# Projection halves in a fixed-point attention, a longer lag in a feed-forward, and value products moved between two stages

### What is the reference?

```python
# layer 0, attention
q, k, v = fix(split(x @ w_qkv.T))
p = fix(softmax(fix(q @ k.T * 0.125)))
x += fix(fix(p @ v) @ w_proj.T + b_proj)
# layer 0, feed-forward
h = q8(interp(q8(x @ w1 + b1)))       # 33 breakpoints of GELU
x += q8(h @ w2 + b2)
# layer 2, lag attention: for every lag 0..31 and head of 16 channels
inner[lag]  = gelu(a[t] + pos[lag] + b[t - lag]);  harm[lag] = gelu(ad[t] + bd[t - lag])
logit[lag]  = inner[lag] @ w_bond - 5 * (1 + tanh(harm[lag] @ w_damage / 2)) + mask
weights     = softmax(logit over lags)
val         = x @ w_val + b_val                    # the products that move
x          += (weights over windows of val) @ w_cproj + b_cproj
```

### What was edited?

1. Fixed-point attention: the matrix engine takes three single tiles (half pairs) per slot, two ahead of the value weighing and one at the slot's end; the other engines take 1, 2, 1, 2 pairs by turns and no longer 2, 1, 2, 1.
2. Feed-forward: the second product is three pairs behind the first, and a finished tile is added to the residual one step later.
3. Lag attention: the value products, and their bias as a one-row product, are made in `windows` behind quad 5 of each group, in the two banks that held the damages; ScalarE copies them to SBUF behind the group's last GELU. The next group's first quad waits for that copy. In `windows_out` ScalarE spreads the kept values into `V32`; PE and DVE lose their value work there.

```diff
@@ attention_fixed_point
-    FIRST = (0, 2, 3, 5, 6)
+    FIRST = (0, 1, 3, 4, 6)
+        def halves_of(v):
+            p, s = v // GS + 1, v % GS
+            return [divmod(2 * PAIRS * p + i, 2) for i in range(3 * s, 3 * s + 3)] if p < PHASES else []
@@ PE: pair(n) becomes half(n, r), of one tile
+            def half(n, r):
+                if n >= 2 and r == 0:
+                    pe.wait_ge(k.moved, n - 1)
...
+                if r == 1:
+                    mm.then_inc(k.filled, 1)
-                for n in todo[:1]:
-                    pair(n)
+                for n, r in todo[:2]:
+                    half(n, r)
...
-                for n in todo[1:]:
-                    pair(n)
+                for n, r in todo[2:]:
+                    half(n, r)
@@ ffn_piecewise
-    LAG = 2
+    LAG = 3
@@ DVE
+                if t >= 1:
+                    dve.wait_ge(k.shifted, t)
...
-                if n > PP and n % PP == LAG + 1:
-                    output(n // PP - 1)
+                if n >= 2 * PP and n % PP == 0:
+                    output(n // PP - 2)
@@ windows, PE
+            def values(g):
+                pe.wait_ge(k.signed, 2 * g + 1)
+                for s in range(GS):
+                    b, half = g * GS + s, k.ps[2 + s // 2][0:S, s % 2 * D:(s % 2 + 1) * D]
+                    for c in range(KC):
+                        nc.tensor.matmul(half, k.XN[:, c, b * S:(b + 1) * S], P["val"][:, c, :], start=(c == 0), stop=False)
+                    mm = nc.tensor.matmul(half, k.ONES[0:1, 0:S], k.A2VB[0:1, :], start=False, stop=True)
+                mm.then_inc(k.val_summed, 1)
...
                 if g:
                     pe.wait_ge(k.combined, 2 * g - 1)
+                    pe.wait_ge(k.val_kept, g)
                 opened(0)
...
                 for j in range(4, QUADS):
                     quad(g, j)
+                    if j == 5:
+                        values(g)
@@ windows, ACT, behind the 32 lags of a group
+                act.wait_ge(k.val_summed, g + 1)
+                nc.scalar.activation(k.VALS[g].rearrange("p (r c) -> p r c", r=2), k.PS[0:S, 2:4, :], ACT.Copy).then_inc(k.val_kept, 1)
@@ windows_out: PE loses values(b), DVE its wait for it and the two adds into V32
-                if v % 2 == 0 and unit(v + 2):
-                    values(v // 2 + 1)
@@ windows_out, ACT, ahead of the copy of the transposed weights
+                b = v // 2 + 1
+                if v % 2 == 0 and b < B:
+                    if b >= RING:
+                        act.wait_ge(k.weighted, 2 * (b - RING) + 2)
+                    v32 = V32[:, b % RING].rearrange("p (a e) w -> p a e w", e=2)
+                    got = k.VALS[b // GS][:, b % GS * D:(b % GS + 1) * D].rearrange("p (a e w) -> p a e w", e=2, w=DH3)
+                    for e in range(2):
+                        done = nc.scalar.activation(v32[:, :, e, DH3 * e:DH3 * e + DH3], got[:, :, e, :], ACT.Copy)
+                    done.then_inc(k.values, 1)
```

More of the change, by code:

```diff
@@ L389, in _ @@
         def _(pe):
-            def pair(n):
+            def half(n, r):
                 p, i = n // PAIRS, n % PAIRS
                 g, h = p // 2, p % 2
-                if n >= 2:
+                if n >= 2 and r == 0:
                     pe.wait_ge(k.moved, n - 1)
[L395 to L401, removed]
+                kind, j = (2, 2 * (i - 4) + r) if i >= 4 else (r, i)
+                at = kind * INNER + h * 512 + j * 128
+                for c in range(KC):
+                    mm = nc.tensor.matmul(lin[n % 2][:, r, 0:GT], k.WQKV[:, c, at:at + 128], k.XN[:, c, g * GT:(g + 1) * GT],
+                                          start=(c == 0), stop=(c == KC - 1))
+                if r == 1:
+                    mm.then_inc(k.filled, 1)
             def scores(v):
@@ L466, in _ @@
             for v in SLOTS:
-                todo = pairs_of(v)
+                todo = halves_of(v)
                 if unit(v):
                     scores(v)
-                for n in todo[:1]:
-                    pair(n)
+                for n, r in todo[:2]:
+                    half(n, r)
                 if unit(v - 4):
@@ L2060, in windows_out @@
         OT = sb("wo_out_t", [128, 2, KC, GT])
-        Tr, PV, val, proj = [k.PS[:, 0:2], k.PS[:, 2:4]], k.ps[4:6], k.ps[6], k.ps[7]
+        Tr, PV, proj = [k.PS[:, 0:2], k.PS[:, 2:4]], k.ps[4:6], k.ps[7]
         def unit(v):
@@ L2090, in _ @@
         def _(pe):
[L2091 to L2097, removed]
             def turn(v):
@@ L2142, in _ @@
         def _(act):
+            act.wait_ge(k.padded, 1)
             for v in SLOTS:
+                b = v // 2 + 1
[7 more added lines that the diff above has]
+                    done.then_inc(k.values, 1)
                 if unit(v):
@@ L2160, in _ @@
         def _(dve):
-            def pairs(ap):
-                return ap.rearrange("p (a e w) -> p a e w", e=2, w=DH3)
             def normalise(b):
@@ L2173, in normalise @@
                 done.then_inc(k.multiplied, 1)
-            dve.wait_ge(k.padded, 1)
             for v in SLOTS:
@@ L2178, in _ @@
                 if v % 2 == 0 and b < B:
[L2179 to L2186, removed]
                     normalise(b)
@@ L2456 @@
              "expert_w0 expert_w1 expert_w2 expert_w3 expert_w4 expert_w5 row_tile0 row_tile1 row_tile2 row_out0 row_out1 row_out2 "
-             "v_rounded v_split relued proj_moved proj_clipped paired marked inverse rows_kept "
+             "v_rounded v_split relued proj_moved proj_clipped paired val_summed val_kept marked inverse rows_kept "
              "returned0 returned1 returned2 returned3 returned4").split()
@@ L2517, in tower @@
         k.ZEROS = k.WB[0:S, 4096:4096 + (S + LAGS) * HEADS]
+        k.VALS = [k.WB[0:S, g * 1024:(g + 1) * 1024] for g in range(6)] + [k.WA[0:S, g * 1024:(g + 1) * 1024] for g in (6, 7)]
         k.F2W1 = k.WA[:, 0:2048].rearrange("p (k n) -> p k n", k=KC)
@@ L2546, in tower @@
          k.row_tile0, k.row_tile1, k.row_tile2, k.row_out0, k.row_out1, k.row_out2,
-         k.v_rounded, k.v_split, k.relued, k.proj_moved, k.proj_clipped, k.paired, k.marked, k.inverse, k.rows_kept,
+         k.v_rounded, k.v_split, k.relued, k.proj_moved, k.proj_clipped, k.paired, k.val_summed, k.val_kept, k.marked, k.inverse, k.rows_kept,
          k.returned0, k.returned1, k.returned2, k.returned3, k.returned4) = steps_own = [sem(n) for n in STEP_SEMS]
```

### What does the profiler show before the change?

One profiled execution on the slowest core, in us unless ns is written; L12 is line 12 of the kernel. 1 busy time (PEld: TensorE's weight loads), 2 busy tenths in 40 slices (PEclk: granted clock), 3 DMA queues, 4 the chain that ended last, 5 costly groups with the idle time before them and its releaser, 6 DMA issues. The chain is left out here.

```text
span 2538.2 us, 47883 instructions
## 1 busy us (share of the span) xinstructions
PE 2152.7 (85%) x18803; PEld 1615.7 (64%) x18803; DVE 1643.2 (65%) x3113; ACT 1247.6 (49%) x2358; POOL 679.9 (27%) x532
## 2 busy tenths in 40 slices
PE   8899899868889999986999777777599997899856
PEld 6677777644458888865988455555377543577544
DVE  1777777648956656654222459999867774799632
ACT  2666776633345545532222358888634411355423
POOL 0677667410000000001333110101000000588534
PEclk9999999879989999987999789989779899799878
DMA  6000000045000000015888400000032000000057
GB/s 221 1 1 2 1 2 1 1 138 154 1 1 1 2 2 2 2 52 189 312 312 301 148 1 10 10 18 10 26 82 59 2 4 1 1 2 2 1 210 240
DMA packets 58633, 160.14 MB, mean 63 GB/s; under 512 B 9274, under 2 KB 37180, under 8 KB 52780
## 3 DMA queue, kind: packets, MB, share of 16 engines
q1 hardware_dynamic: 52268, 140.30, 16.9%
q0 software_dynamic: 6144, 16.79, 1.9%
HBM read 124.98 MB, written 32.08 MB: 62 GB/s over the span
## 5 line engine op out<-in xcount | busy, mean ns | idle before, releaser
L172 POOL TENSOR_TENSOR normed_x<-ln_centred,ln_rstd 128x832 f32<-128x832 f32 x27 | 52.9, 1965 | 1034.8 <-ACT ln_rstd L164 1034.7
L318 PE MATMUL banks<-normed_x,weights_a 128*128 128x260 f32 x768 | 209.2, 398 | 3.6 <-PEq L214 3.6
L1930 ACT ACTIVATE w_inner<-w_inner 128x1040 f32<-128x1040 f32 (+31 forms) x256 | 207.2, 868 | 8.3 <-DVE w_inner L2008 4.6
L399 PE MATMUL banks<-normed_x,weights_a 128*128 128x260 f32 x768 | 194.9, 399 | 2.3 <-PEq L214 2.3
L1821 PE MATMUL banks<-w_inner,attn_logit_weights 128*32 128x260 f32 (+25 forms) x2048 | 130.1, 385 | 59.4 <-ACT w_inner L1930 59.4
L2003 DVE SCALAR_TENSOR_TENSOR w_inner<-w_as,pos_term,w_bs 128x520 f32<-128x520 f32 (+31 forms) x256 | 157.6, 624 | 32.4 <-ACT w_bs L1900 20.4
L1618 DVE TENSOR_TENSOR tile_buffers<-tile_act,banks 128x128 f32<-128x128 f32 x160 | 46.0, 288 | 184.0 <-ACT tile_act L1464 183.9
L399 PEld LDWEIGHTS banks<-normed_x,weights_a 128*128 128x128 f32 x768 | 141.4, 194 | 25.0 <-issue 2.4
L1821 PEld LDWEIGHTS banks<-w_inner,attn_logit_weights 128*32 128x32 f32 x2048 | 93.6, 124 | 87.4 <-ACT w_inner L1930 75.9
L318 PEld LDWEIGHTS banks<-normed_x,weights_a 128*128 128x128 f32 x768 | 133.4, 192 | 20.6 <-issue 3.9
L1392 PE MATMUL banks<-tile_buffers,weights_b 128*128 128x128 f32 x992 | 133.1, 282 | 9.8 <-DMA weights_b<-in_experts 7.7
(11 more groups left out here) (369 smaller groups left out, 5399.7 us busy)
## 6 DMA issues: line engine op xcount, KB each, us to landing
weights_b<-in_experts SPq DMA_DIRECT2D x27, 1536.0 KB, 7.9
weights_more<-in_experts SPq DMA_DIRECT2D x13, 1536.0 KB, 8.6
skewed_weights<-weights_b SPq DMA_DIRECT2D x8, 1576.2 KB
weights_b<-in_experts SPq DMA_DIRECT2D x16, 641.0 KB, 5.5
wo_weights<-skewed_weights SPq DMA_DIRECT2D x32, 264.1 KB
patches<-in_patches SPq DMA_DIRECT2D x8, 768.0 KB, 9.3
weights_a<-in_attn_wqkv SPq DMA_DIRECT2D x2, 3072.0 KB, 11.6
moe_shared<-expert_rows SPq DMA_DIRECT2D x12, 512.0 KB, 6.3
```

The costliest lines, as they stand in the source:

```text
L172: nc.gpsimd.tensor_tensor(dst[:, :, cols[t]], XC[:, t], RB[:, t % 2].unsqueeze(1).to_broadcast([128, KC, FT]), ALU.mult).then_inc(k.normed, 1)
L318: mm = nc.tensor.matmul(bank[:, 0:GT], k.WQKV[:, c, at:at + 128], k.XN[:, c, g * GT:(g + 1) * GT], start=(c == 0), stop=(c == KC - 1))
L399: mm = nc.tensor.matmul(lin[n % 2][:, r, 0:GT], k.WQKV[:, c, at:at + 128], k.XN[:, c, g * GT:(g + 1) * GT], start=(c == 0), stop=(c == KC ...
L1930: nc.scalar.activation(inner, inner, ACT.Gelu).then_inc(k.gelu0, 1)
```

### What were the times without the change?

| what | value |
|---|---|
| time, median of 3 (lowest to highest) | 2545.72 us (2540.44 to 2549.01) |
| the profiled execution: its own time, its span | 2539.99 us, 2538.2 us |
| mean granted clock of the matrix engine | 0.913 |
| PE, DVE, ACT, POOL busy | 85%, 65%, 49%, 27% |
| fixed-point attention, about | 70 to 545 us of the span |
| first feed-forward, about | 570 to 695 us |
| `windows`, about | 1475 to 1835 us |
| `windows_out`, about | 1840 to 1965 us |

### What did the forecast say?

The prediction took PE to bound `windows_out` and DVE to bound `windows` and the feed-forward. It summed 24 + 14 + 4 - 14 = 28 us off 2545.72, about 2518 us, with a range from 2485 to 2549.

### Faster or slower?

New time over old: 1.0055, so slower.

The changed kernel takes 2557.34 us (median of 8 runs, 2554.89 to 2561.07), against 2546.18 us for the kernel before (8 runs). The ratio is 1.0055, with a 95% interval of 1.003 to 1.0079: slower by about half a per cent.

A forecast was written before the change was run, and what follows sets the result against it.

The forecast's parts named there:

- forecast 24 us saved: In `windows_out`, PE-bound: removing 40.4 us of value products saves 24 us, the rest lost to ScalarE copies and start-up waits.
- forecast 14 us lost: In `windows`, DVE-bound: value products behind quad 5 delay later quads, costing DVE 14 us over eight groups.
- 1.75 us per group: In `windows`: estimated DVE loss per group from later quads and ScalarE's added copy, plus 14 us over eight groups.
- 6.2 us per group: In `windows`: PE time for 24 value instructions behind quad 5, at 0.26 us each.
- The prediction's counter-case: PE's 6.2 us reach DVE whole, plus 50 us; `windows_out` returns 20, attention 14; about 2562 us; slower given 0.14.
- forecast 14 us gained: In fixed-point attention: one tile in every slot covers part of the scores' 24.8 us wait for copied probabilities, gaining 14 us.
- forecast 4 us gained: In the feed-forward: DVE-bound at 19.24 of 20 us, so the longer lag returns little, 4 us.

### Why was the prediction wrong?

The forecast was 2518 us, faster than before; the kernel took 2557 us, slower by 0.55%. The main cause: the value products were not saved but moved to a place where they hold up VectorE, and the stage that they left runs at half the matrix clock without them. `windows` got 46.1 us longer (and its tail 5.7) and `windows_out` 18.8 us, against 46.3 us gained in the two early stages by the same measure.

1. **`windows_out`, forecast 24 us saved, measured 18.8 us lost. This step failed in kind.** The prediction took the 40.4 us of the value products off a matrix engine that was busy all the time, and priced what was left at its old speed. The speed changed: the granted clock of a steady stretch is 1.00 before and 0.50 after, that is 2.4 and 1.2 GHz, and an image takes 4.0 us in the mean of the stage where it took 3.5, though the stage before, too, had begun at 0.50 and reached 1.00 only some 35 us in. That the clock is the cause is shown by adding work: with value products back in the stage, unread by anyone, the whole kernel took 2538.72 us, not 2557.34. With a burst of such products at the stage's head the clock rose, and fell back to 0.50 behind it; with the burst and the unread products together it stood at 1.00, and the stage took 118.2 us, not 142.9, at 3.1 us per image. The clock has two levels in these stages, and figures between them are stretches in which it changed. The Trainium skill, on its page "TensorE: Matmul & The Clock Gate", Part 1, names the same two states of the gate, half rate and full rate; the trace agrees, with 0.50 and 1.00 in the steady stretches.

2. **`windows`, forecast 14 us lost, measured 46.1 us. The mechanism was right and the size was not.** The prediction saw that DVE binds the stage, that the products stand in front of quads 6 and 7 and that PE's idle time lies ahead of quad 5, and then booked 1.75 us per group, an estimate with no row behind it. The 6.2 us per group that had been reckoned for the value work hold at full clock only: one group took 6.4 us at 1.00, five took 7.2 to 7.5 us at 0.84 to 0.88, and two took 11.8 us at 0.50, since in these seven groups the clock was at 0.50 when the products began, behind PE's wait for ScalarE. DVE's wait for the quads grew from 9.3 to 49.4 us, 5 us per group, with single waits up to 9.5 us. With the products one quad earlier, where ScalarE's exponential and table loads keep PE waiting anyway, all eight groups took 6.4 us at a clock of 1.00, DVE's wait was 10.4 us, the stage took 341.1 us, and the kernel 2513.23. With four one-pass products of zeros in their place, the copy and its waits kept, the stage took 342.3 us. So the copy and its waits cost some 7 us at most, and the place of the products the rest; the single wait for ScalarE's tanh behind the stage, 9.3 us, was 3.5 us again in both of these kernels. The prediction's counter-case, in which the products reach DVE whole at 50 us, was near the truth for this stage.

3. **Fixed-point attention, forecast 14 us gained, measured 34.5. Mechanism right, size short.** The wait of the scores for the copied probabilities fell from 24.8 to 2.1 us, so one single tile per slot covers nearly all of it, where 14 us had been booked. Two other waits of PE fell too: for the weighed values that GpSimd rounds ahead of the projection from 8.0 to 2.4 us, and for the bank of the weighed values to be moved out from 19.2 to 15.8 us.

4. **First feed-forward, forecast 4 us gained, measured 11.8. Size short.** The densest stretch, with DVE busy for 19.24 of 20 us, had been taken for the stage. DVE waited 16.7 us in all for first products moved out of PSUM, and 7.6 us after the change, as two lines of DVE's waits show, before and after. In both, one wait of 7.1 us stands at the start, ahead of the first hidden tile, so the wait that fell, by 9.1 us, is nearly all of what came behind it.

```profile
DVE f_rounded L752 <- ACT f_moved L734: 16.7, 8, 7.1
```

```profile
DVE f_rounded L757 <- ACT f_moved L739: 7.6, 2, 7.1
```

The first two parts alone, with the old lag attention, took 2483.9 us against 2542.79: by themselves they gain 2.3%. The rest of the span differs by a few us between executions, and single runs of the kernel before lie between 2526.59 and 2550.84 us, so a few us of the sum stay unassigned.

What stays open: whether the lean stream of `windows_out`, at full clock, would be faster than the stream with value products, since no run held that clock without them; and what sets the moment at which the clock rises.

### What carries over to other kernels?

Work that moves from a stage bound by one engine to a stage bound by another is priced by its place in the second stage: find the long wait that the engine has there anyway, and put the work into it, since one quad earlier made some 40 us here. Before taking work off the matrix engine, ask what its clock will do; in this kernel a stage that lost its 256-column products never left the half clock, and got slower for it. When a small net change sums several edits, compare stage lengths first: here +46 and +19 us hid a gain of 46.

### What did the hardware show unexpectedly?

A stage can show the matrix engine busy all the time and yet run it at half clock: in the changed `windows_out` the profile has PE busy for 20.00 of 20 us at a granted clock of 0.50, and its work there is transposes, 65-column weighings and a few projections. A burst of 40 instructions of 256-column products took the clock up in the same stage, and it came down again behind the burst; with four such instructions more per image behind the same burst it stayed at 1.00 to the end of the stage. Without a burst the value products took longer to see the clock rise: it stood at 0.50 for the first 35 us of the stage in the kernel before, and from 1855 to 1950 us in the profiled execution with the unread products alone.

The recorded lengths of single instructions don't show what the lower level costs, because they overlap: 1024 weighings of 315 ns would make 323 us, in a stage of 142.9 us. The median of a 260-column projection product was 641 ns at 0.50 and 383 ns at 1.00, that of a 65-column weighing 315 and 222 ns: factors of 1.67 and 1.42. A run of instructions one behind the other shows more. The 32 of quad 5 took 2.77 us at 0.50 and 1.51 us at 1.00, and the 24 of a group's value work 11.8 and 6.4 us: factors of 1.83 and 1.85.
